# Projection stage: head sums and gate products streamed into one open PSUM bank

## What was changed

The squares move from GpSimd to ScalarE, into two buffers that lie in a tile that a later stage fills. The head sums and gate products of all units are summed into one bank of 96 rows that stays open from the first unit to the last: a zero-padded selection matrix (`headsel`, `wb`) is the stationary side, and puts each unit's sums into its own rows, while 512 columns of squares or of x stream by. At the end one copy, four transposes and one copy turn them into `raw`; the copies of each unit fall away. The filtered v is turned into two banks in place of one. GpSimd clears the two padded matrices before their loads.

```diff
@@ -151,28 +151,31 @@
 
 def qkv_stage(nc, d, keep):
 
+    NR = 3 * B * NH
     with ExitStack() as ctx:
         sc = Scope(nc, ctx, "qkv")
         ident, v_all, raw = keep["ident"], keep["v_all"], keep["raw"]
         w = sc.sb("w", [P, KD, 3 * D])
-        wb = sc.sb("wb", [P, KD, NH])
+        wb = sc.sb("wb", [P, KD, 2 * NR])
         taps = sc.sb("taps", [P, 6, CONV])
         staps = sc.sb("staps", [P, KD, FIRS])
-        headsel = sc.sb("headsel", [P, 2])
+        headsel = sc.sb("headsel", [P, 2 * NR])
+        stat = keep["fl_all"][:].rearrange("p t e -> p (t e)")[0:NR, 0:S]
         xt = sc.sb("xt", [P, 2, KD, S])
         pre = sc.sb("pre", [P, 6, CONV - 1 + S])
         conv = sc.sb("conv", [P, 6, S])
         act = sc.sb("act", [P, 2, 6, FIRS - 1 + S])
         fsf = sc.sb("fsf", [P, 2, KD, S])
-        sq = sc.sb("sq", [P, 4, S])
+        room = keep["do_all"][:].rearrange("p t e -> p (t e)")
+        sq = room[:, 0:8 * S].rearrange("p (a j s) -> p a j s", a=2, j=4)
         kst = sc.sb("kst", [P, 2, NC, D])
         fst = sc.sb("fst", [P, 2, NC, D])
         ab = sc.sb("ab", [P, 2, NC, NH, BLK])
         bank = [sc.ps(f"mm{i}") for i in range(3)]
-        small = [sc.ps(f"small{i}") for i in range(2)]
+        statb = sc.ps("stat")
         kvb = [sc.ps(f"kv{i}") for i in range(2)]
-        fsb = sc.ps("fs")
-        own = [fsb[:, 0:256], kvb[1][:, 0:256]]
+        fsb = [sc.ps(f"fs{i}") for i in range(2)]
+        own = [fsb[1][:, 0:256], kvb[1][:, 0:256]]
 
         w_in = sc.sem("weights_loaded")
         zeroed = sc.sem("pads_zeroed")
@@ -192,7 +195,8 @@
         k_ev = sc.sem("k_copied")
         v_ev = sc.sem("v_copied")
         fs_ev = sc.sem("short_copied")
-        raw_ev = sc.sem("raw_copied")
+        rows_set = sc.sem("rows_zeroed")
+        stat_ev, stat_turned, raw_ev = sc.sem("sums_copied"), sc.sem("sums_turned"), sc.sem("raw_copied")
         fs_out = [sc.sem(f"short_stored{i}") for i in range(2)]
         own_done, own_ev = sc.sem("blocks_done"), sc.sem("blocks_copied")
         own_out = [sc.sem(f"blocks_stored{i}") for i in range(2)]
@@ -208,12 +212,13 @@
                 for j, name in enumerate(("Wq", "Wk", "Wv")):
                     sp.dma_start(w[:, :, j * D:(j + 1) * D],
                                  d["L0_attn_" + name].rearrange("(k p) n -> p k n", p=P)).then_inc(w_in, 16)
-                sp.dma_start(wb[:], d["L0_attn_Wb"].rearrange("(k p) n -> p k n", p=P)).then_inc(w_in, 16)
+                sp.wait_ge(rows_set, 2)
+                sp.dma_start(wb[:, :, NR - NH:NR], d["L0_attn_Wb"].rearrange("(k p) n -> p k n", p=P)).then_inc(w_in, 16)
                 for j, name in enumerate(("conv_q_w", "conv_k_w", "conv_v_w")):
                     sp.dma_start(taps[:, 2 * j:2 * j + 2, :],
                                  d["L0_attn_" + name].rearrange("(k p) n -> p k n", p=P)).then_inc(w_in, 16)
                 sp.dma_start(staps[:], d["L0_attn_fir_short_w"].rearrange("(k p) n -> p k n", p=P)).then_inc(w_in, 16)
-                sp.dma_start(headsel[:], d["c_headsel"]).then_inc(w_in, 16)
+                sp.dma_start(headsel[:, NR - 2:NR], d["c_headsel"]).then_inc(w_in, 16)
 
                 def load(u, par, n):
                     at_least(sp, beta_done, u - 1)
@@ -250,11 +255,9 @@
                             mm = nc.tensor.matmul(bank[m % 3][:], w[:, k, m * P:(m + 1) * P], xt[:, par, k],
                                                   start=(k == 0), stop=(k == KD - 1))
                         mm.then_inc(mm_done, 1)
-                    at_least(pe, raw_ev, u - 1)
-                    for c in range(NC):
-                        for k in range(KD):
-                            mm = nc.tensor.matmul(small[par][:, c * NH:(c + 1) * NH], xt[:, par, k, c * P:(c + 1) * P],
-                                                  wb[:, k], start=(k == 0), stop=(k == KD - 1))
+                    for k in range(KD):
+                        mm = nc.tensor.matmul(statb[0:NR], wb[:, k, NR - NH - u * NH:2 * NR - NH - u * NH], xt[:, par, k],
+                                              start=(isinstance(u, int) and u == 0 and k == 0), stop=False)
                     mm.then_inc(beta_done, 1)
 
                 def turns(u, par, n):
@@ -267,19 +270,17 @@
                             mm = nc.tensor.transpose(kvb[c % 2][:, j * P:(j + 1) * P],
                                                      act[:, par, 2 + j, FIRS - 1 + c * P:FIRS - 1 + (c + 1) * P], ident[:])
                         mm.then_inc(kv_done, 1)
-                        at_least(pe, fs_ev, u * 4 + c)
+                        at_least(pe, fs_ev, u * 4 + (c - 1))
                         for j in range(KD):
-                            o = (c % 2) * D + j * P
-                            mm = nc.tensor.transpose(fsb[:, o:o + P], fsf[:, par, j, c * P:(c + 1) * P], ident[:])
+                            mm = nc.tensor.transpose(fsb[c % 2][:, j * P:(j + 1) * P], fsf[:, par, j, c * P:(c + 1) * P], ident[:])
                         mm.then_inc(fst_done, 1)
                     pe.wait_ge(fs_ev, u * 4 + 4)
                     pe.wait_ge(v_ev, u * 4 + 4)
                     pe.wait_ge(sq_done, u + 1)
-                    for c in range(NC):
-                        for j in range(4):
-                            o = 16 + (j // 2) * 16 + c * NH + (j % 2) * 2
-                            mm = nc.tensor.matmul(small[par][:, o:o + 2], sq[:, j, c * P:(c + 1) * P], headsel[:],
-                                                  start=True, stop=True)
+                    for j in range(4):
+                        at = NR - 2 - (1 + j // 2) * B * NH - (j % 2) * 2
+                        mm = nc.tensor.matmul(statb[0:NR], headsel[:, at - u * NH:at - u * NH + NR], sq[:, par, j],
+                                              start=False, stop=(isinstance(u, int) and u == B - 1 and j == 3))
                     mm.then_inc(ss_done, 1)
                     for c in range(NC):
                         for j in range(2):
@@ -291,7 +292,14 @@
                                     mm = nc.tensor.matmul(own[i][q * BLK:(q + 1) * BLK, o:o + BLK], kk, kk, start=True, stop=True)
                     mm.then_inc(own_done, 1)
 
-                pipeline(pe, B, [(2, turns), (0, products)])
+                for t in range(B + 2):
+                    for j, stage in ((2, turns), (0, products)):
+                        if 0 <= t - j < B:
+                            stage(t - j, (t - j) % 2, (t - j) // 2)
+                pe.wait_ge(stat_ev, 1)
+                for c in range(NC):
+                    mm = nc.tensor.transpose(bank[0][:, c * NR:(c + 1) * NR], stat[:, c * P:(c + 1) * P], ident[0:NR, 0:NR])
+                mm.then_inc(stat_turned, 1)
 
             @block.scalar
             def _(act_e):
@@ -312,6 +320,8 @@
                     for m in range(6):
                         act_e.wait_ge(conv_done, u * 6 + (m + 1))
                         nc.scalar.activation(act[:, par, m, FIRS - 1:], conv[:, m], ACT.Silu).then_inc(silu_done, 1)
+                    act_e.wait_ge(silu_done, u * 6 + 4)
+                    nc.scalar.activation(sq[:, par], act[:, par, 0:4, FIRS - 1:], ACT.Square).then_inc(sq_done, 1)
 
                 def copy_turned(u, par, n):
                     at_least(act_e, k_out[par], n * 16)
@@ -328,6 +338,8 @@
                     ins.then_inc(own_ev, 1)
 
                 pipeline(act_e, B, [(1, silu), (2, copy_turned), (0, copy_out)])
+                act_e.wait_ge(ss_done, B)
+                nc.scalar.activation(stat, statb[0:NR], ACT.Copy).then_inc(stat_ev, 1)
 
             @block.vector
             def _(dve):
@@ -369,24 +381,21 @@
                     for c in range(NC):
                         dve.wait_ge(fst_done, u * 4 + (c + 1))
                         nc.vector.tensor_copy(fst[:, par, c],
-                                              fsb[:, (c % 2) * D:(c % 2 + 1) * D]).then_inc(fs_ev, 1)
-                    dve.wait_ge(ss_done, u + 1)
-                    dve.wait_ge(beta_done, u + 1)
-                    for j in range(3):
-                        ins = nc.vector.tensor_copy(raw[:, j, :, bass.ds(u * NH, NH)],
-                                                    small[par][:, j * 16:(j + 1) * 16].rearrange("p (c h) -> p c h", h=NH))
-                    ins.then_inc(raw_ev, 1)
+                                              fsb[c % 2][:, 0:D]).then_inc(fs_ev, 1)
 
                 pipeline(dve, B, [(2, copy_turned), (1, short), (0, convolve)])
+                dve.wait_ge(stat_turned, 1)
+                nc.vector.tensor_copy(raw[:].rearrange("p j c e -> p c j e"),
+                                      bank[0][:, 0:NC * NR].rearrange("p (c j e) -> p c j e", c=NC, j=3)).then_inc(raw_ev, 1)
+                dve.wait_ge(raw_ev, 1)
 
             @block.gpsimd
             def _(pool):
-
-                def squares(u, par, n):
+                nc.gpsimd.memset(wb[:], 0.0).then_inc(rows_set, 1)
```

(8 more changed lines are left out.)

## The program it belongs to

```python
x = hidden_states
b, l, _ = x.shape
q = jax.nn.silu(causal_dwconv(x @ Wq, conv_q_w)).reshape(b, l, NH, DK)
k = jax.nn.silu(causal_dwconv(x @ Wk, conv_k_w)).reshape(b, l, NH, DK)
v = jax.nn.silu(causal_dwconv(x @ Wv, conv_v_w)).reshape(b, l, NH, DV)
beta = jax.nn.sigmoid(x @ Wb)
...
def l2norm(x):
    return x * jax.lax.rsqrt(jnp.sum(x * x, -1, keepdims=True) + 1e-06)
...
vf = v.reshape(b, l, NH * DV)
fir_short = causal_dwconv(vf, fir_short_w.reshape(NH * DV, FIR_S)).reshape(b, l, NH, DV)
```

## Baseline

| | |
|---|---|
| median of 3 runs | 2077.36 us |
| profiled execution, its time | 2084.57 us |
| its span | 2082.9 us |
| mean granted TensorE clock | 0.818 |
| PE busy | 1669.1 us (80%) |
| DVE busy | 1459.3 us (70%) |
| ACT busy | 785.2 us (38%) |
| POOL busy | 434.0 us (21%) |
| last `raw` copy of the projection stage starts | 257.9 us |

### Profiler output for the unedited kernel

One profiled execution on the slowest core, in us unless ns is written; L12 is line 12 of the kernel. 1 busy time (PEld: TensorE's weight loads), 2 busy tenths in 40 slices (PEclk: granted clock), 3 DMA queues, 4 the chain that ended last, 5 costly groups with the idle time before them and its releaser, 6 DMA issues. The chain is left out here.

```text
span 2082.9 us, 30434 instructions
## 1 busy us (share of the span) xinstructions
PE 1669.1 (80%) x9645; PEld 1283.6 (62%) x9646; DVE 1459.3 (70%) x4412; ACT 785.2 (38%) x1561; POOL 434.0 (21%) x334
## 2 busy tenths in 40 slices
PE   5988732899999568887265899999989654999996
PEld 3665632899999534544224466655666454899996
DVE  6667588888888458885677789988894324456665
ACT  4345395344444344443022433453333320333331
POOL 1222201445454000000001222213232000122221
PEclk8767755789988677766677899999999855999998
DMA  7623344213222221100220000000000050766662
GB/s 182 172 77 91 112 178 159 45 43 62 59 45 48 76 64 41 31 30 12 60 67 0 2 2 11 12 12 0 11 11 11 10 176 24 230 199 192 194 193 61
DMA packets 188407, 156.44 MB, mean 75 GB/s; under 512 B 109873, under 2 KB 165364, under 8 KB 186906
## 3 DMA queue, kind: packets, MB, share of 16 engines
q1 hardware_dynamic: 180762, 133.27, 22.2%
q0 software_dynamic: 7552, 22.03, 3.3%
HBM read 123.28 MB, written 41.42 MB: 79 GB/s over the span
## 5 line engine op out<-in xcount | busy, mean ns | idle before, releaser
L2273 ACT ACTIVATE expert_hT<-expert_h_bank,expert_b1s 128x128 f32<-128x128 f32 x320 | 91.3, 369 | 191.2 <-PE expert_h_bank L2245 191.2
L2245 PE MATMUL expert_h_bank<-expert_xT,expert_w1s 128*128 128x128 f32 x1280 | 152.2, 278 | 0.0
L2245 PEld LDWEIGHTS expert_h_bank<-expert_xT,expert_w1s 128*128 128x128 f32 x1280 | 148.4, 194 | 0.5
L2257 PE MATMUL expert_o_bank<-cross_w_all,expert_hT 128*128 x640 | 144.6, 379 | 0.0
L1803 POOL TENSOR_TENSOR dec_fo<-dec_fo,keep_x_all 128x1024 f32<-128x1024 f32 x8 | 21.6, 2699 | 552.3 <-ACT dec_fo L1699 552.3
L2257 PEld LDWEIGHTS expert_o_bank<-cross_w_all,expert_hT 128*128 128x128 f32 x640 | 118.6, 190 | 14.5
L1570 PE MATMUL dec_r_bank<-dec_xfT,dec_w 128*128 128x512 f32 x256 | 113.9, 603 | 6.6 <-ACT dec_xfT L1712 6.6
L1593 PE MATMUL dec_o_bank<-dec_w,dec_hid 128*128 128x256 f32 x512 | 111.9, 379 | 0.8 <-ACT dec_hid L1718 0.8
L348 DVE SCALAR_TENSOR_TENSOR qkv_conv<-qkv_pre,qkv_taps,qkv_conv 128x512 f32<-128x512 f32 x144 | 96.1, 740 | 15.3 <-ACT qkv_conv L307 15.3
L1593 PEld LDWEIGHTS dec_o_bank<-dec_w,dec_hid 128*128 128x128 f32 x512 | 97.2, 190 | 14.8 <-ACT dec_hid L1718 1.6
L250 PE MATMUL qkv_mm_bank<-qkv_xt,qkv_w 128*128 128x512 f32 x192 | 94.5, 651 | 12.1 <-DMA qkv_xt<-in_x_T 11.5
(11 more groups left out here) (444 smaller groups left out, 4140.7 us busy)
## 6 DMA issues: line engine op xcount, KB each, us to landing
expert_w1s<-in_L_ffn_W SPq DMA_DIRECT2D x40, 1024.0 KB, 5.7
toeplitz<-in_fir_pad SPq DMA_DIRECT2D x8, 1024.0 KB, 13.5
qk_T<-qkv_act POOLq DMA_DIRECT2D x32, 256.0 KB, 5.5
long_toep<-toeplitz SPq DMA_DIRECT2D x8, 1024.0 KB, 4.6
delta_kq<-qk_T SPq DMA_DIRECT2D x32, 256.0 KB, 3.3
cross_w_all<-in_L_ffn_W SPq DMA_DIRECT2D x8, 1024.0 KB, 10.7
expert_b2s<-in_L_ffn_b SPq DMA_DIRECT2D x40, 128.0 KB, 3.4
qkv_xt<-in_x_T SPq DMA_DIRECT2D x8, 512.0 KB, 4.7
```

Source lines behind the costliest of these rows:

```text
L2245: mm = nc.tensor.matmul(hb[par][i][:, m * P:(m + 1) * P], w1s[:, slot, k, f:f + P], xT[:, par, k], start=(k == 0), stop=(k == KD - 1))
L2257: mm = nc.tensor.matmul(ob[par][:, 0:D], hT[:, par, k], w2f[:, bass.ds(e * (HT * D) + k * D, D)], start=(k == 0), stop=(k == HT - 1))
L2273: ins = nc.scalar.activation(hT[:, par, f], hb[par][i][:, m * P:(m + 1) * P], ACT.Gelu, bias=b1s[:, slot, f:f + 1])
```

## Measured

New time over old: 0.9856, so faster.

The kernel after takes 2047.46 us (median of 4 runs, 2040.99 to 2059.63) against 2077.34 us before (4 runs). The ratio is 0.9856, with a 95% interval of 0.9817 to 0.9895: about 30 us faster. The two profiled executions took 2084.57 and 2059.63 us.

What follows compares the result with a forecast made beforehand. The prediction took VectorE to set the projection stage's pace, with a ScalarE and TensorE loop close behind. Six steady units at 1 us each plus about 4 us from the last units gave 10 us: 2067 us, range 2048 to 2083.

Steps and rivals of the forecast that it cites:

- VectorE's loop: Projection stage, before the change: VectorE sets the pace, 27.7 us between convolutions, 3.1 us more where it waits 7.25 us.
- a loop through silu, ScalarE's copies and TensorE: Projection stage, convolution end to next convolution: stands close behind VectorE's, gains the square, 26.5 us fast or about 31 slow.
- VectorE's savings of about 8 us: Projection stage, per unit: VectorE sheds the wait, the 0.34 us copies and most of the 4.38 us tensor_scalar.
- 2.0 us for the square: ScalarE in the projection stage: squaring 2048 columns takes about 2.0 us, going by four silus in 2.18 us.
- 3.6 us for the sums: TensorE's head sums: 8 passes of 512 columns take some 3.6 us, or about 7 us at half clock.
- the fast case: Projection stage, loop through ScalarE and TensorE: summed to 26.5 us per unit; dense passes lifting the clock gain up to 4 us.
- the 6 us for the six steady units: Projection stage, six steady units: each gains 1 us, 6 us in all.
- the slow case: Projection stage, loop through ScalarE and TensorE: about 31 us per unit; little gain while the clock stays low.
- 4 us from the last units: End of the projection stage: the last units' short filter comes earlier, gaining about 4 us.
- The rival: TensorE's longer pause keeps half clock through head sums and first products: units 31.5 to 32 us, kernel 2084; no separate chance.

## Looking back

### Why the prediction was wrong

The change moved squares from GpSimd to ScalarE, freed VectorE of a wait for each unit's head sums, and streamed head sums and gate products as 512-column passes (dense) where 2 or 4 columns had been multiplied at a time (token by token). The main cause of the measured 30 us is the streamed form of head sums and gate products together, through TensorE's clock: with both streamed alone, the squares left on GpSimd and VectorE left waiting, the kernel took 2050.3 us against 2078.9 before; with both undone and all else kept, 2075.3 us. In the traces streaming alone gives 19.8 of the 23.5 us that the stage gained: it gives more than the whole change in the six steady intervals (17.9 us against 15.6), and 1.8 of 7.9 us at the ends of the stage. In the kernel after, as 8 passes of 512 columns the head sums of a unit took 3.67 us at the granted clock of 1.00, where 32 passes of 2 columns took 6.98 us at 0.50 in five of eight units before, and the block products behind them 1.3 in place of 3.4 us. At the full clock the two forms differ by little (3.67 us, against 3.88 to 4.35 us in the three units of before where the token-wise sums ran mostly at 1.00), so that most of the gain is clock and not work. The granted clock from 40 us to the first VectorE instruction of the next stage rose from 0.71 to 0.88. If each moment was at 0.50 or 1.00, a mean of c stands for a share 2 x (1 - c) at the half clock: 130 of 224 us before, 48 of 200 us after (an estimate from these means).

The prediction was 2067 us with a range of 2048 to 2083; the kernel took 2047.46 us, and gained 30 us where 10 were forecast. In the pair of traces the stage gained 23.5 us: 15.6 in the six steady units (6 forecast), 5.0 at the end (4 forecast) and 2.95 at the start (not forecast). The rest, up to the 30 us between the medians, cannot be placed, as the part behind the stage differs by up to 15 us from trace to trace. Step by step:

- That VectorE's loop set the pace, at 27.7 us or 3.1 us more by the wait for the sums: right. The convolutions started 30.8 us apart in four of the last five steady units, and 27.7 us in the fifth, where the wait was 4.07 us (the 4.17 us of the prediction belong to the unit behind it).
- That a loop through silu, ScalarE's copies and TensorE takes over, and that VectorE's savings of about 8 us mostly become idle time: right. VectorE was idle 4.5 to 6.0 us ahead of each steady convolution.
- The terms of that loop: 2.0 us for the square (measured 1.89), 3.6 us for the sums (the row that it went by gives 3.7; measured 3.67), 26.5 us in the fast case (27.5 to 27.7 in three of the last five steady units, 28.1 and 28.9 in the others). The loop came out 1 us longer than summed. Which term was short stays open, as the prediction gives the sum without all its terms. A likely one is the convolution: 12.00 us in one piece before, it now holds a wait of 0.96 us for ScalarE's second copy.
- The failed step: the 6 us for the six steady units. "So a unit gains little while the clock stays low, and up to 4 us where the dense passes lift it. Over six steady units I take 1 us each, 6 us". This takes the slow case, about 31 us per unit with the clock at half, as the usual one, and it did not happen. The sums took 3.67 to 4.1 us in all steady units but one (4.88), and the convolutions of the last six units gained 2.6 us each: the second convolution's lead was 2.95 us (37.40 against 34.45), the last one's 18.56 us (219.39 against 200.83). The clock's answer to the new form was the largest term, and it was averaged away in place of being made a case of its own.
- 4 us from the last units: 5.0 us measured, 23.5 at the next stage's start less 18.56 at the last convolution. The first units gave another 2.95 us that the sum left out: the first tensor_scalar, without GpSimd's square beside it, took 1.46 us in place of 4.10.
- The rival, that the longer pause keeps the clock at half through sums and first projections: the pause did grow (from 3.67 to 5.90 us), but the half clock lasted 3.5 to 7 us around it, in place of about 17 us in most units before.

What did not help: with the squares put back on GpSimd the kernel took 2038.9 us. The square on ScalarE lies in the loop that binds, while the 6.08 us that VectorE, with the square beside it on GpSimd, needs for 2.73 us of work fit into its idle time.

The streaming works only whole. With the gate products token by token again, the kernel took 2069.8 us and the streamed sums 5.9 to 6.6 us in all units but the last (3.67 us), as the clock stayed down 10 us; with the head sums token by token, 2076.9 us; with the gate products streamed alone on the kernel before, 2084.5 us. Open stays why the form of the gate products, which end some 10 us ahead of the sums, changes how soon the clock returns: the clock fell as late behind them, and the pause was as long (5.88 against 5.90 us). Open stays too whether the narrower stationary side (32 columns against 96) has a part in the two runs that stream the gate products without the head sums; it was not tried apart.

### What to carry to other kernels

A burst of very short matmuls can fill TensorE in the profile and still leave it at the half clock, and then it also slows what stands behind it: read the granted clock in windows of a few microseconds around each pause, and price a change of form at both levels, as two cases. Turning the product round, so that few columns stand still and 512 stream by into a bank left open, cost about as many microseconds at the full clock here, and kept that clock. And once an engine is off the binding loop, work taken from its neighbour is not a gain if it lands on an engine that is in it.

### What the runs showed of the hardware that was not expected

- With head sums and gate products token by token but all else as after, TensorE was busy 2.50 of 2.50 us with 2-column matmuls at 1.00 and fell to 0.50 right after; in the kernel before it stayed at 0.50 through 6.95 us of them.
- GpSimd's 128x2048 square slowed not only VectorE's tensor_scalar (two took 0.87 us without it, 4.38 us with it) but also scalar_tensor_tensor: four took 6.08 us beside a 3.81 us square, 2.73 us without one. In the kernel before, where the square began with the tensor_scalar, those four took 2.72 us.
